# A two-layer attention and expert kernel: own values behind the last key transposes, the last layer norm's first half taken into expert 0, and two column sums and two layer norm copies moved from VectorE to ScalarE

## The chip, the core and the metric

The kernel runs on one core of a Trainium2 chip. Its engines are TensorE (PE; PEld is its weight load), VectorE (DVE), ScalarE (ACT), GpSimd (POOL) and SyncE (SP), which issues all DMAs. The metric is the device time of one execution in microseconds, lower is better, as the median of several runs.

## The reference

512 tokens (two sequences of 256) with 512 features go through two layers, in float32.

```python
# layer 0
x = x + matmul(fake_quant(layernorm(x)), fake_quant(ctx))      # per sequence, 8 bit
x = x + ffn(layernorm(x))        # 1792 hidden, NF4 weights: Wd(silu(Wg x) * (Wu x))
# layer 1
y = layernorm(x)
q = rms_norm(y @ Wq)             # 32 heads of 128
k = rms_norm(concat(ctx, y) @ Wk); v = concat(ctx, y) @ Wv     # 8 key/value heads, 512 + 256 keys
x = x + softmax(q k' / sqrt(128)) v @ Wo
y = layernorm(x)
x = x + shared(y) + sum over the top 2 of 16 experts           # 4 shared and 16 experts of 128 hidden
```

## The kernel before

Every engine has its own program (`@block.sync`, `gpsimd`, `scalar`, `tensor`, `vector`), written out by hand in the order in which it runs. Semaphores join them, each counted up by the instruction that it is named for (`v_hi`, `attn_added`). An engine runs strictly in its order, so all that stands behind a waiting instruction waits too. The work around the change is set by these five orders alone.

Most products are of split numbers: each operand has a high float16 part, copied by ScalarE (`copy`, L443; names in `_hi`), and a low one, the rest, subtracted by VectorE (names in `_lo` or `split`). `product` (L751) then issues three matmuls for each 128 rows of the contraction. A 128x512 result over four such steps is 12 matmuls. The big transposes are TensorE matmuls with an identity (L736, L741, L829).

The tiles are 128 tokens (TT = 4) or 128 context rows (CT = 8), with KD = 4 blocks of features. PSUM has eight banks of 128x512. The stages:

- Start (0 to 63 us): context values 0 to 5 are projected (`project_ctx_values`), and in between the quantised product of layer 0 is made, whose column sums (L791) go to `xn` by VectorE (L1255) and are used in the adds at L1264 and L1266. The second layer norm follows, its transposes, and the copies of these (`xnT32`, two by ScalarE, two by VectorE at L1318).
- NF4 layer (63 to about 290 us): 14 units in `pair`s. ScalarE makes curves of the codes (L504), VectorE combines them to float32 weights in six terms of two halves (`combine_term`, L1187), TensorE does gate and up (`gate_up`, L809) and down (`down`, L816). VectorE makes the hidden product in `activate` (L1274). Beside it, keys of the context are projected, normed and transposed. `split_weights` (L1193) makes the low part of the key weights, wanted by the first `project_keys`.
- Way into attention (about 290 to 338 us): for each own tile t, z = 8 + t: keys, values, key norm, key transposes (`transpose_keys`, then `keys_hi`, L536, and `keys_lo`, L1289); with the last tile the queries of heads 0 to 3, whose sums of squares TensorE makes by matmuls with ones (`sum_squares`, L913 and L914). `query_out` makes the high part of a query and its two squares; its squares wait until the sums of the query before have been read from the buffer (`q_sumsq`).
- Attention (338 to 775 us): 8 groups of 16 steps (4 heads x 4 tiles). A step is scores (L975, L976), row maximum (L1407), its product (L1416), exponential (L684), high part (ScalarE) and low part (GpSimd, L437), and a DMA transpose of the probabilities (L372). Outputs follow 8 and more steps later: `attend`, `out_hi` and `out_lo` (L1426), `project_out` and `add_attention` (L1434). The weights of the next groups come by `load_wq` and `load_wo` and are split at L1361 and L1367.
- Way out (775 to 801 us): the last outputs, the last layer norm in two halves (`layernorm_steps`, here a generator whose steps are dealt out between the adds), its transposes, copies (L443) and low parts (L1353), and `expert_in(0, 0)`.
- Experts (801 to 959 us): 20 experts, `expert_in` and `expert_out` on TensorE, `expert` on ScalarE and on VectorE (hidden product L1531, weights' low part L1439, adds L1525), with the router of `route` between the first ones.

The output projections of all tiles alternate between two banks, and each waits for the add before the last one:

```python
wait_past(pe, attn_added, GROUP * S + h - 1)
product(PROJ[h % 2], ..., (h,), o_projected)
```

## Time and profile before

| | |
|---|---|
| median of 3 runs | 964.33 us (963.97 to 965.97) |
| the profiled execution's own time | 961.18 us |
| its span | 959.0 us |
| mean granted clock of TensorE | 0.99 |
| TensorE busy | 887.4 us, 93% |
| VectorE busy | 764.8 us, 80% |
| ScalarE busy | 636.8 us, 66% |
| GpSimd busy | 220.2 us, 23% |

The page describes the profiled execution. A busy share is an average over all stages; which engine a stage waits for is read from the timeline and the waits. Times of the timeline count from the start of the span. A wait for several semaphores is put down to the one that came last.

### The profile page before, as it was taken

Reading aid. Unit: us, or ns where it says so; the run is one execution under the profiler, and the core shown is the slowest. Engines: PE = TensorE matmul, PEld = TensorE weight load, DVE = VectorE, ACT = ScalarE, POOL = GpSimd, SP = SyncE. Lnnn points to the kernel's source line nnn. Section 1 sums busy time; section 2 is a strip of 40 time slices with the busy share of each in tenths; the row PEclk is TensorE's granted clock in tenths of the full one; section 3 lists DMA queues with packets and bytes.
Section 4 is the critical chain, followed back from the end, with each engine's and each line's share of the span. In section 5 each row is a group of like instructions: output and inputs, shape, how many; then the busy total and the mean of one; then the engine's idle time right before and its main releaser. Section 6 shows DMA issues by size and latency. Waiting matters only on the chain.

```text
span 959.0 us, 14228 instructions
## 1 busy us (share of the span) xinstructions
PE 887.4 (93%) x4248; PEld 422.0 (44%) x4248; DVE 764.8 (80%) x1366; ACT 636.8 (66%) x936; POOL 220.2 (23%) x147
## 2 busy tenths in 40 slices
PE   2898999999999878999999999999999879999998
PEld 1443444444454434444544444454544334444443
DVE  7999999999585567888788788878778876777776
ACT  6766989897276578777787777877777815333331
POOL 0000000000000035545445454454545500000000
PEclk9999999999999979999999999999999998999999
DMA  8532343342110039886877677678669762233301
GB/s 328 172 94 84 114 132 101 101 126 66 44 66 1 0 76 188 137 165 140 175 156 157 126 166 157 127 162 162 127 131 184 150 180 66 99 100 113 111 4 44
DMA packets 222212, 115.86 MB, mean 121 GB/s; under 512 B 203232, under 2 KB 203232, under 8 KB 222176
## 3 DMA queue, kind: packets, MB, share of 16 engines
q1 hardware_dynamic: 222176, 115.41, 51.0%
q8 instruction: 19, 0.31, 0.1%
q14 instruction: 17, 0.14, 0.0%
HBM read 64.01 MB, written 1.05 MB: 68 GB/s over the span
## 4 chain that ended last, share of the span: by engine, by line
issue 58%; POOL 21%; PE 17%; DVE 2%; ACT 1%; DMA 1%; POOLq 0%; SPq 0%; DVEq 0%; ACTq 0%
POOL arena L437 21%; PE psum L751 17%; ACT arena L443 1%; DMA arena<-wo 1%; DVE arena L1434 0%; DVE arena L1525 0%; POOLq L436 0%; DVE arena L1156 0%; SPq L372 0%; ACT arena L684 0%; DVE arena L1367 0%; DVE row_max L1407 0%; DVE bn L1139 0%; DVE arena L1426 0%; DVE arena L1534 0%
## 5 line engine op out<-in xcount | busy, mean ns | idle before, releaser
L751 PE MATMUL psum<-arena 128*128 128x512 f16 x2640 | 601.2, 381 | 31.9 <-DVE arena L1361 8.9
L751 PEld LDWEIGHTS psum<-arena 128*128 128x128 f16 (+1 forms) x2640 | 254.8, 98 | 345.3 <-issue 48.5
L437 POOL TENSOR_TENSOR arena<-arena 128x768 f16<-128x768 f32 x128 | 218.7, 1709 | 549.3 <-ACT arena L443 549.3
L443 ACT ACTIVATE arena<-arena 128x768 f16<-128x768 f32 (+2 forms) x220 | 193.4, 898 | 100.7 <-DVE arena L1531 72.5
L684 ACT ACTIVATE arena<-psum,neg_max,rq_now 128x768 f32<-128x768 f32 x128 | 126.9, 991 | 83.0 <-DVE neg_max L1416 81.4
L1407 DVE TENSOR_REDUCE row_max<-psum 128x1 f32<-128x768 f32 x128 | 122.1, 954 | 50.4 <-PE psum L976 49.5
L1187 DVE SCALAR_TENSOR_TENSOR arena<-arena 128x768 f32<-128x768 f32 x168 | 148.4, 952 | 2.3 <-ACT arena L504 2.2
L975 PE MATMUL psum<-arena 128*128 (+1 forms) x384 | 133.4, 383 | 1.3 <-ACT arena L684 1.1
L504 ACT ACTIVATE arena<-arena,curve_b 128x1536 f32<-128x1536 int32 (+1 forms) x84 | 127.8, 1566 | 5.2 <-DVE arena L1187 4.4
L443 ACT ACTIVATE arena<-psum 128x512 f16<-128x512 f32 (+3 forms) x126 | 72.6, 585 | 73.6 <-PE psum L751 62.5
L976 PE MATMUL psum<-arena 128*128 (+1 forms) x384 | 105.5, 275 | 0.0
L809 PE MATMUL psum<-arena 128*128 128x512 f32 x224 | 98.5, 593 | 2.6 <-DVE arena L1187 2.6
L1434 DVE SCALAR_TENSOR_TENSOR arena<-psum,inv_sum,arena 128x512 f32<-128x512 f32 x128 | 95.4, 745 | 4.6 <-PE psum L751 2.6
L809 PEld LDWEIGHTS psum<-arena 128*128 128x128 f32 x224 | 42.5, 190 | 56.2 <-issue 51.9
L1439 DVE SCALAR_TENSOR_TENSOR arena<-arena 128x1536 f16<-128x1536 f32 x20 | 35.1, 1757 | 35.2 <-ACT arena L443 35.2
L975 PEld LDWEIGHTS psum<-arena 128*128 (+1 forms) x384 | 37.6, 98 | 45.6 <-ACT arena L684 3.5
L1525 DVE SCALAR_TENSOR_TENSOR arena<-psum,combine,arena 128x512 f32<-128x512 f32 x80 | 54.3, 744 | 0.0
L816 PE MATMUL psum<-arena 128*128 128x512 f32 x112 | 51.0, 598 | 1.3 <-DVE arena L1274 1.3
L976 PEld LDWEIGHTS psum<-arena 128*128 (+1 forms) x384 | 37.7, 98 | 14.2
L1416 DVE TENSOR_SCALAR neg_max<-row_max,rq_now 128x1 f32<-128x1 f32 x128 | 27.4, 214 | 6.4 <-DVE rq_v L1382 1.2
L1367 DVE SCALAR_TENSOR_TENSOR arena<-arena 128x1024 f16<-128x1024 f32 x16 | 20.2, 1260 | 15.1 <-ACT arena L443 15.1
L816 PEld LDWEIGHTS psum<-arena 128*128 128x128 f32 x112 | 20.7, 190 | 24.3 <-issue 20.1
(125 smaller groups left out, 550.5 us busy)
## 6 DMA issues: line engine op xcount, KB each, us to landing
arena<-experts SPq DMA_DIRECT2D x20, 768.0 KB, 4.4
arena<-codes SPq DMA_DIRECT2D x14, 768.0 KB, 6.1
arena<-absmax SPq DMA_DIRECT2D x28, 384.0 KB, 5.0
arena<-wq SPq DMA_DIRECT2D x8, 1024.0 KB, 6.2
arena<-wo SPq DMA_DIRECT2D x16, 512.0 KB, 4.5
arena<-ctx_t SPq DMA_DIRECT2D x2, 1024.0 KB, 10.7
arena<-wv SPq DMA_DIRECT2D x2, 1024.0 KB, 12.8
arena<-ctx SPq DMA_DIRECT2D x2, 1024.0 KB, 15.0
```

What stands on the lines that cost most here:

```text
L437: pool.tensor_tensor(lo, probs[n % 2], hi, ALU.subtract).then_inc(probs_split, 1)
L443: nc.scalar.activation(o, i, ACT.Copy, scale=scale).then_inc(done, 1)
L504: nc.scalar.activation(target[name], source[name], ACT.Abs if name == "bend" else ACT.Square, scale=CURVES[name][0], bias=curve_b[:, f:f + ...
L684: nc.scalar.activation(probs[n % 2], SCORE[n % 2], ACT.Exp, scale=rq_now[:, h * TT + s:h * TT + s + 1], bias=neg_max[:, n % 4:n % 4 + 1], ...
L751: m = nc.tensor.matmul(o, lhs(a, k), rhs(b, k), start=first and n == 0, stop=last and n == total - 1)
L809: m = nc.tensor.matmul(o, w0[b][:, c + k * P:c + (k + 1) * P], xnT32[:, k, :], start=k == 0, stop=k == KD - 1)
L816: m = nc.tensor.matmul(DOWN[t], h0[b][:, t * P:(t + 1) * P], w0[b][:, 2 * D:3 * D], start=first, stop=True, skip_group_check=True)
L975: nc.tensor.matmul(o[:, 0:CTX], q, key_head(KTc[kb], g, b * CTX, CTX), start=p == 0, stop=p == parts - 1)
L976: m = nc.tensor.matmul(o[:, CTX:KEYS], q, key_head(KTl[kb], g, b * (KEYS - CTX), KEYS - CTX), start=p == 0, stop=p == parts - 1)
L1187: vec.scalar_tensor_tensor(o[:, r], in0[:, r], scalar, in1[:, r], op0, op1).then_inc(terms_combined, 1)
L1407: return step.did(vec.tensor_reduce(row_max[:, c], SCORE[n % 2], AX, ALU.max))
L1434: vec.scalar_tensor_tensor(x_res[:, s, :], PROJ[h % 2], inv_sum[:, c:c + 1], x_res[:, s, :], ALU.mult, ALU.add)\
```

## The change

It has three places.

1. Start: the two column-sum copies go from VectorE to ScalarE, ahead of the key weight copies; ScalarE makes all four layer norm copies; VectorE splits the key weights behind unit 1's terms instead of ahead of them.
2. Way into attention: the values of the last own tile are projected behind the last key transposes, which take the banks KV0 and KV1 instead of GATE and UP. The sums of squares of queries 0 to 2 move accordingly. The splits of the next group's query weights (`wq_lo(1, ...)`) come ahead of the first row maximum, and the last values' low parts behind them.
3. Way out: the last tile's four projections have a bank each and wait less (`TAIL_BANKS`). The first half (256 tokens) of the last layer norm is done earlier in VectorE's order, transposed apart, copied twice by ScalarE (float32 to `early32` and float16), and its low part is made by GpSimd. Experts 0 and 1 are multiplied in halves of 256 tokens (`expert_in_half`). Expert 1 is loaded at step 10 of the last group instead of 15, and its weights are split at step 17 instead of at the end.

```diff
-        KEY_BANKS = ((bank[0], bank[1]), (bank[2], bank[3]), (bank[0], bank[1]), (bank[2], bank[3]), (KV0, KV1), (GATE, UP))
+        KEY_BANKS = ((bank[0], bank[1]), (bank[2], bank[3]), (bank[0], bank[1]), (bank[2], bank[3]), (KV0, KV1), (KV0, KV1))
...
+        TAIL_BANKS = (bank[5], bank[4], bank[6], bank[7])
...
+        EARLY, LATE = slice(0, TOK // 2), slice(TOK // 2, TOK)
...
-                    if n == STEPS - 1 and last:
+                    if n == 10 and last:
                         load_expert(1, 1)
...
+            for k in range(KD):
+                pool.wait_ge(early_copied, k + 1)
+                pool.wait_ge(early_hi, k + 1)
+                pool.tensor_tensor(xnT[1][:, k, EARLY], early32[:, k, :], xnT[0][:, k, EARLY], ALU.subtract).then_inc(early_lo, 1)
...
             ctx_values_hi(0)
+            for b in range(NB):
+                act.wait_ge(colsum_done, b + 1)
+                copy(xn[:, b, :], bank[4 + b], qp[:, 2:3], colsum_read)
             act.wait_ge(wk_loaded, 16)
...
-            for k in range(0, KD, 2):
+            for k in range(KD):
                 act.wait_ge(ln_transposed, k + 1)
                 copy(xnT32[:, k, :], LN_BANK0[k], 1.0, ln_hi)
...
-                values_hi(z, own_values(0, t), (GATE, UP))
+                else:
+                    values_hi(z, own_values(0, t), (GATE, UP))
...
             keys_hi(z, key_tile(0, z), KEY_BANKS[TT + 1])
             wq_part(1, 0)
             wq_part(1, 1)
+            values_hi(z, own_values(0, TT - 1), (GATE, UP))
...
             probs_high(KVH - 1, STEPS - 1)
+            expert_hi(1, 1)
             for n in range(STEPS, LAST):
                 S = due(KVH - 1, n, OUT)
                 if S is not None:
                     out_hi(S, (n - OUT) // GROUP)
-            expert_hi(1, 1)
+            for k in range(KD):
+                act.wait_ge(early_transposed, k + 1)
+                copy(early32[:, k, :], LN_BANK2[k][:, EARLY], 1.0, early_copied)
+                copy(xnT[0][:, k, EARLY], LN_BANK2[k][:, EARLY], 1.0, early_hi)
             for k in range(KD):
                 act.wait_ge(ln_transposed, 2 * KD + k + 1)
-                copy(xnT[0][:, k, :], LN_BANK2[k], 1.0, ln_hi)
+                copy(xnT[0][:, k, LATE], LN_BANK2[k][:, LATE], 1.0, ln_hi)
...
-            def transpose_ln(banks, normed, early=0, of=xn):
-                pe.wait_ge(x_normed, normed + (early or TT))
+            def transpose_ln(banks, normed, tiles=range(TT), of=xn, done=ln_transposed):
+                pe.wait_ge(x_normed, normed + tiles[-1] + 1)
                 for k in range(KD):
-                    for t in range(early):
-                        nc.tensor.transpose(banks[k][:, t * P:(t + 1) * P], of[:, t, k * P:(k + 1) * P], ident[:, :])
-                if early:
-                    pe.wait_ge(x_normed, normed + TT)
-                for k in range(KD):
-                    for t in range(early, TT):
+                    for t in tiles:
                         m = nc.tensor.transpose(banks[k][:, t * P:(t + 1) * P], of[:, t, k * P:(k + 1) * P], ident[:, :])
-                    m.then_inc(ln_transposed, 1)
+                    m.then_inc(done, 1)
...
                         project_queries(h, Q0_BANK[h])
-                    sum_squares(0, 0)
-                pe.wait_ge(v_hi, 2 * z)
-                pe.wait_ge(v_split, 2 * z)
-                project_values(z, own_rows(t), (GATE, UP))
-                if t == TT - 1:
-                    sum_squares(0, 1)
                     pe.wait_ge(k_copied, 2 * z + 2)
+                if t < TT - 1:
+                    pe.wait_ge(v_hi, 2 * z)
+                    pe.wait_ge(v_split, 2 * z)
+                    project_values(z, own_rows(t), (GATE, UP))
                 transpose_keys(z - 1, KEY_BANKS[t + 1], (z - 1) % 2)
+            sum_squares(0, 0)
             for h in range(2, GROUP):
                 queries_read(h - 1)
                 project_queries(h, Q0_BANK[h])
+                if h == 2:
+                    sum_squares(0, 1)
+            pe.wait_ge(k_hi, 2 * z)
+            pe.wait_ge(k_split, 2 * z)
+            transpose_keys(z, KEY_BANKS[TT + 1], z % 2)
+            pe.wait_ge(v_hi, 2 * z)
+            pe.wait_ge(v_split, 2 * z)
+            project_values(z, own_rows(TT - 1), (GATE, UP))
             sum_squares(0, 2)
-            pe.wait_ge(v_hi, 2 * z + 2)
-            pe.wait_ge(v_split, 2 * z + 2)
-            transpose_keys(z, KEY_BANKS[TT + 1], z % 2)
             for done in (k_hi, k_split):
...
-                wait_past(pe, attn_added, GROUP * S + h - 1)
+                tail = isinstance(S, int) and S == KVH * TT - 1
+                if not tail or h >= 2:
+                    wait_past(pe, attn_added, GROUP * S + h - (3 if tail else 1))
...
-                product(PROJ[h % 2], lambda a, k: OT[s % 2][a][:, k, :], lambda b, k: w_o[b][:, k, :], (h,), o_projected)
+                o = TAIL_BANKS[h] if tail else PROJ[h % 2]
+                product(o, lambda a, k: OT[s % 2][a][:, k, :], lambda b, k: w_o[b][:, k, :], (h,), o_projected)
...
                     if first and n == 1:
+                        pe.wait_ge(v_hi, 2 * (CT + TT))
+                        pe.wait_ge(v_split, 2 * (CT + TT))
                         next_queries(1, 0, range(2))
                         next_queries(1, 0, (2,))
...
-            pe.wait_ge(probs_ready, KVH * STEPS)
-            transpose_ln(LN_BANK2, 3 * TT, early=2, of=xn_last)
...
+            def expert_in_half(e, tokens, done=(None, None), wait_for=lambda k: None):
+                for j in range(2):
+                    product(bank[4 + 2 * e + j][:, tokens], lambda a, k: e_w[e][a][:, k * 2 * P + j * P:k * 2 * P + (j + 1) * P],
+                            lambda b, k: xnT[b][:, k, tokens], range(KD), done[j], wait_for=wait_for if j == 0 else lambda k: None)
...
-            expert_in(0, 0)
+            def early_expert(e):
+                pe.wait_ge(ew_hi, e + 1)
+                pe.wait_ge(ew_split, e + 1)
+                expert_in_half(e, EARLY, wait_for=early_split)
+            pe.wait_ge(probs_ready, KVH * STEPS)
+            transpose_ln(LN_BANK2, 3 * TT, range(2), xn_last, early_transposed)
+            pe.wait_ge(attn_added, STEPS * KVH - 2)
+            early_expert(0)
+            pe.wait_ge(early_hi, KD)
+            transpose_ln(LN_BANK2, 3 * TT, range(2, TT), xn_last)
+            pe.wait_ge(attn_added, STEPS * KVH)
+            early_expert(1)
+            expert_in_half(0, LATE, (e_gate_done, e_up_done), late_split)
             route()
-            expert_in(1, 1)
+            expert_in_half(1, LATE, (e_gate_done, e_up_done))
...
             for b in range(NB):
-                dve.wait_ge(colsum_done, b + 1)
-                vec.tensor_scalar(xn[:, b, :], bank[4 + b], qp[:, 2:3], None, ALU.mult).then_inc(colsum_read, 1)
                 for t in range(2 * b, 2 * b + 2):
...
+                if not with_keys:
+                    split_weights(wk32, w_k, wk_hi, wk_split)
                 norm = key_rms(i - 1) if with_keys else iter(())
                 for d in range(TERMS):
...
-            for k in range(1, KD, 2):
-                dve.wait_ge(ln_transposed, k + 1)
-                vec.tensor_copy(xnT32[:, k, :], LN_BANK0[k]).then_inc(ln_ready, 1)
...
-            split_weights(wk32, w_k, wk_hi, wk_split)
...
-            def ln_lo(done, banks):
+            def ln_lo(done, banks, tokens=slice(0, TOK)):
                 for k in range(KD):
-                    dve.wait_ge(ln_hi, done + k + 1)
-                    vec.tensor_tensor(xnT[1][:, k, :], banks[k], xnT[0][:, k, :], ALU.subtract).then_inc(ln_ready, 1)
-            ln_lo(2, LN_BANK1)
+                    dve.wait_ge(ln_hi, KD + done + k + 1)
+                    vec.tensor_tensor(xnT[1][:, k, tokens], banks[k][:, tokens], xnT[0][:, k, tokens], ALU.subtract).then_inc(ln_ready, 1)
+            ln_lo(0, LN_BANK1)
...
-                values_lo(z, own_values(0, t), own_values(1, t), (GATE, UP))
+                else:
+                    values_lo(z, own_values(0, t), own_values(1, t), (GATE, UP))
                 keys_lo(z - 1, key_tile(0, z - 1), key_tile(1, z - 1), KEY_BANKS[t + 1])
             run(query_rms(0, 0))
             for h in range(2, GROUP):
                 query_lo(0, h, Q0_BANK[h])
             keys_lo(z, key_tile(0, z), key_tile(1, z), KEY_BANKS[TT + 1])
+            wq_lo(1, 0)
+            wq_lo(1, 1)
+            values_lo(z, own_values(0, TT - 1), own_values(1, TT - 1), (GATE, UP))
...
+                o = TAIL_BANKS[h] if isinstance(S, int) and S == KVH * TT - 1 else PROJ[h % 2]
...
-                    if first and n == 0:
-                        wq_lo(1, 0)
-                        wq_lo(1, 1)
...
                 if n == STEPS + 4:
                     dve.wait_ge(attn_added, STEPS * KVH - 2 * GROUP)
-                if n > STEPS + 4:
-                    for _ in range(3):
+                if n in (STEPS + 4, STEPS + 5):
+                    for _ in range(6):
                         next(front, None)
-                if n == LAST - 2:
+                if n == STEPS + 6:
                     run(front)
+                if n == STEPS + 1:
+                    expert_lo(1, 1)
+                if n == LAST - 5:
                     dve.wait_ge(attn_added, STEPS * KVH - GROUP)
                     next(back)
             dve.wait_ge(attn_added, STEPS * KVH)
             run(back)
-            ln_lo(2 + KD, LN_BANK2)
-            expert_lo(1, 1)
+            ln_lo(KD, LN_BANK2, LATE)
```

On VectorE at the start, between the layer norm copies and the third term of unit 1 (L1187 is a half of a term, L1193 a quarter of the key weights' split, L1199 values' low parts), before:

```order
L1187 SCALAR_TENSOR_TENSOR arena<-arena 128x768 [waits terms_combined,absmax_loaded]
L1199 SCALAR_TENSOR_TENSOR arena<-psum,arena 128x512 [waits v_hi] x4
L1193 SCALAR_TENSOR_TENSOR arena<-arena 128x1024 [waits wk_hi] x4
L1327 TENSOR_TENSOR w_qk<-norm_in 128x1 [waits norms_loaded]
...
L1331 SCALAR_TENSOR_TENSOR r_w_lo<-rw,r_w_hi 128x64 [waits dve_step]
```

and after it (the same lines are now L1223, L1229, L1235; L1308 is the hidden product of unit 0):

```order
L1223 SCALAR_TENSOR_TENSOR arena<-arena 128x768 [waits terms_combined]
L1235 SCALAR_TENSOR_TENSOR arena<-psum,arena 128x512 [waits v_hi] x4
L1359 TENSOR_TENSOR w_qk<-norm_in 128x1 [waits norms_loaded]
L1363 SCALAR_TENSOR_TENSOR r_w_lo<-rw,r_w_hi 128x64 [waits dve_step]
...
L1308 SCALAR_TENSOR_TENSOR arena<-psum,arena 128x512 [waits up_done,gate_activated]
L1223 SCALAR_TENSOR_TENSOR arena<-arena 128x768 [waits terms_combined] x4
L1235 SCALAR_TENSOR_TENSOR arena<-psum,arena 128x512 [waits v_hi] x2
L1223 SCALAR_TENSOR_TENSOR arena<-arena 128x768 [waits terms_combined,absmax_loaded]
L1223 SCALAR_TENSOR_TENSOR arena<-arena 128x768 [waits terms_combined]
L1229 SCALAR_TENSOR_TENSOR arena<-arena 128x1024 [waits wk_hi] x4
```

The L1229 row, four instructions, now stands behind the last term of unit 1 and ahead of unit 2.

On ScalarE ahead of the first exponential (L620 and L621 are a query's squares, L536 the keys' high part, L684 the exponential), before:

```order
L443 ACTIVATE arena<-psum 128x512 [waits q_projected]
L620 ACTIVATE q_sq_hi<-psum 128x512 [waits q_sumsq]
L621 ACTIVATE arena<-psum 128x512
L536 ACTIVATE arena<-psum,w_qk 128x4x128 [waits k_transposed] x2
L443 ACTIVATE arena<-arena 128x1024 [waits q_projected,wq_loaded] x2
L684 ACT_TABLE_LOAD
```

and after it:

```order
L452 ACTIVATE arena<-psum 128x512 [waits q_projected]
L632 ACTIVATE q_sq_hi<-psum 128x512 [waits q_sumsq]
L633 ACTIVATE arena<-psum 128x512
L545 ACTIVATE arena<-psum,w_qk 128x4x128 [waits k_transposed] x2
L452 ACTIVATE arena<-arena 128x1024 [waits q_projected,wq_loaded] x2
L452 ACTIVATE arena<-psum 128x512 [waits v_projected] x2
L697 ACT_TABLE_LOAD
```

The values' copies moved behind the query weights; the last keys' copies still stand behind the squares that wait for `q_sumsq`, and on TensorE the sums that count it up now stand behind the values:

```order
L840 MATMUL psum<-ident,arena 128x128 [waits k_normed,k_split,k_hi]
L840 MATMUL psum<-ident,arena 128x128 x7
L762 MATMUL psum<-arena 128x512 [waits v_split,v_hi]
L762 MATMUL psum<-arena 128x512 x23
L923 MATMUL psum<-ones_hi,q_sq_hi 128x1 [waits sumsq_read,sq_split,q_squared]
```

On TensorE at the way out, from the first transposes of the last layer norm to the router, before:

```order
L736 MATMUL psum<-ident,arena 128x128 [waits x_normed,probs_ready]
L736 MATMUL psum<-ident,arena 128x128 x7
L741 MATMUL psum<-ident,arena 128x128 [waits x_normed]
L741 MATMUL psum<-ident,arena 128x128 x7
L751 MATMUL psum<-arena 128x512 [waits ln_hi,ln_ready,ew_split,ew_hi]
```

and after it:

```order
L752 MATMUL psum<-ident,arena 128x128 [waits x_normed,probs_ready]
L752 MATMUL psum<-ident,arena 128x128 x7
L762 MATMUL psum<-arena 128x256 [waits early_hi,ew_split,early_lo,ew_hi,attn_added]
...
L762 MATMUL psum<-arena 128x256 x14
L752 MATMUL psum<-ident,arena 128x128 [waits x_normed,early_hi]
L752 MATMUL psum<-ident,arena 128x128 x7
L762 MATMUL psum<-arena 128x256 [waits early_hi,ew_split,early_lo,ew_hi,attn_added]
...
L762 MATMUL psum<-arena 128x256 [waits ln_ready,ln_hi]
L762 MATMUL psum<-r_w_hi,arena 128x16
```

Expert 0's early half stands between the two groups of transposes, expert 1's early half and expert 0's late half behind them.

## Rows read from the trace of the kernel before

**Rows 1.** The page's busy times, TensorE: us, share of the span, instructions.
```profile
PE 887.4 (93%) x4248; PEld 422.0 (44%) x4248; DVE 764.8 (80%) x1366; ACT 636.8 (66%) x936; POOL 220.2 (23%) x147
```
**Rows 2.** The timeline, 26 to 98 us: start us, duration us, engine, line, operation, [idle before]
```profile
28.95 3.90 ACT L443 ACTIVATE arena<-arena 128x1024 f16<-128x1024 f32 x4
...
31.55 0.75 DVE L1255 TENSOR_SCALAR arena<-psum,qp 128x512 f32<-128x512 f32 x1
...
33.64 10.52 PE L751 MATMUL psum<-arena 128*128 128x512 f16 x48
...
45.72 1.97 PE L741 MATMUL psum<-ident,arena 128*128 128x128 f32 x16 [1.56 <-DVE arena L1156]
...
47.53 15.70 PE L751 MATMUL psum<-arena 128*128 128x512 f16 x72
...
49.24 1.68 ACT L443 ACTIVATE arena<-psum 128x512 f32<-128x512 f32 x3
...
64.51 4.62 DVE L1193 SCALAR_TENSOR_TENSOR arena<-arena 128x1024 f16<-128x1024 f32 x4
...
79.97 10.51 DVE L1187 SCALAR_TENSOR_TENSOR arena<-arena 128x768 f32<-128x768 f32 x12
...
81.84 7.13 PE L809 MATMUL psum<-arena 128*128 128x512 f32 x16 [2.65 <-DVE arena L1187]
...
94.00 3.60 PE L816 MATMUL psum<-arena 128*128 128x512 f32 x8
```
**Rows 3.** The timeline, 334 to 347 us, the way into attention.
```profile
334.50 1.27 ACT L536 ACTIVATE arena<-psum,w_qk 128x512 f16<-128x512 f32 x2
...
335.86 1.40 DVE L1289 SCALAR_TENSOR_TENSOR arena<-psum,w_qk,arena 128x512 f16<-128x512 f32 x2
...
337.36 0.16 PE L913 MATMUL psum<-ones_hi,q_sq_hi 128*128 128x1 bf16 x1 [2.93 <-DVE arena L1289]
...
339.69 0.96 DVE L1407 TENSOR_REDUCE row_max<-psum 128x1 f32<-128x768 f32 x1 [2.43 <-PE psum L976]
...
340.91 2.35 DVE L1361 SCALAR_TENSOR_TENSOR arena<-arena 128x1024 f16<-128x1024 f32 x2
...
343.07 1.69 POOL L437 TENSOR_TENSOR arena<-arena 128x768 f16<-128x768 f32 x1 [340.93 <-ACT arena L443]
...
343.18 1.61 DVE L1110 TENSOR_SCALAR rq_next<-rq_v 128x8 int32<-128x8 int32 x1
...
346.74 0.99 ACT L684 ACTIVATE arena<-psum,neg_max,rq_now 128x768 f32<-128x768 f32 x1 [3.75 <-DVE neg_max L1416]
...
346.77 0.38 PE L975 MATMUL psum<-arena 128*128 128x512 f16 x1
```
**Rows 4.** The timeline, 781 to 841 us, the way out of attention.
```profile
781.67 0.81 PE L751 MATMUL psum<-arena 128*128 128x512 f16 x3 [0.87 <-DVE arena L1434]
...
784.88 1.64 DVE L1434 SCALAR_TENSOR_TENSOR arena<-psum,inv_sum,arena 128x512 f32<-128x512 f32 x2
...
791.59 1.97 PE L741 MATMUL psum<-ident,arena 128*128 128x128 f32 x8 [4.21 <-DVE arena L1156]
...
800.67 0.69 DVE L1531 SCALAR_TENSOR_TENSOR arena<-psum,arena 128x512 f32<-128x512 f32 x1 [3.58 <-PE psum L751]
...
840.04 10.15 PE L751 MATMUL psum<-arena 128*128 128x512 f16 x46 [1.90 <-DVE arena L1525]
```
**Rows 5.** Busy times by stretch: us, length, PE, PEld, DVE, ACT, POOL busy, granted clock, DMA.
```profile
336.00:337.00 1.00, 0.00 (x0) 0.00 (x0) 1.00 (x2) 1.00 (x2) 0.00 (x0) 0.50 0.00 0
...
346.00:347.00 1.00, 1.00 (x6) 0.46 (x5) 0.91 (x4) 0.26 (x1) 0.00 (x0) 0.92 0.99 192
...
348.00:352.00 4.00, 2.00 (x11) 0.91 (x10) 2.93 (x5) 3.97 (x7) 1.64 (x1) 1.00 0.09 19
...
790.00:791.00 1.00, 0.00 (x0) 0.00 (x0) 0.89 (x5) 0.00 (x0) 0.00 (x0) 0.50 0.00 0
```
**Rows 6.** The chain of waits (first row) and the DMA issues, 735 to 785 us (second).
```profile
753.93 4.84 DMA arena<-wo
...
arena<-experts SPq DMA_DIRECT2D x4, 768.0 KB, 6.9
```

23 lines of the change are left out of this document (13 added, 10 removed).

## The prediction, made blind

> **What bounds the kernel now.** I read the page first: TensorE is busy for 93% of the span [rows 1], so only places where it idles, or runs at its lower clock, can give time back. Then the timeline by engine around the three places that the diff touches.
>
> **Start of the program** [rows 2]. The reader should see two TensorE waits on VectorE: 1.56 us ahead of the transposes of the second layer norm (45.72), and 2.65 us ahead of the second gate/up product (81.84), whose weights VectorE finishes only after the 4.62 us in which it splits the key weights (64.51).
>
> **Way into attention** [rows 3]. TensorE idles 2.93 us ahead of the first scores (337.36), until VectorE has the low half of the last own keys. Then the second exponential starts only at 346.74, since VectorE first splits the query weights of the next group (2.35 us) and then holds one four-element operation for 1.61 us.
>
> **Way out of attention** [rows 4]. TensorE and VectorE alternate over the last four output projections (0.87 us of idle time at 781.67), then TensorE waits 4.21 us for the last two tiles of the layer norm. Expert 0's hidden product is done at 800.67. The last wait of weight is at 840.04 (1.90 us, on an add of VectorE); behind it TensorE runs with almost none to the end.
>
> **Clock** [rows 5]: 1.00 is 2.4 GHz, 0.50 is 1.2 GHz. It was down at 336 and at 790, in both long idle times, and came back shortly before or in the microsecond from 346.
>
> **The change part by part, start of the program.** VectorE loses the two column-sum copies: 0.75 us each and the gap behind each, 0.87 + 0.84 = 1.7 us by the distance to the next operation. Its layer norm ends at 44.0 instead of 45.7, but TensorE has own work until 33.64 + 10.52 = 44.16, so the transposes start at 44.2: 1.5 us earlier. ScalarE takes the column sums while it waits for them, so its key weight copies (28.95) start only behind the second sum, for which TensorE is done at about 32.1 (31.55 is VectorE's first copy): 3.8 us later. A wait for the value projections (until 44.2) absorbs that. It now makes four layer norm copies instead of two, at 1.68 / 3 = 0.56 us each from 49.24, to 51.5. TensorE wants them when value projection 3 is done, 44.2 + 1.8 + 24 x 0.218 (15.70 / 72) = 51.2: 0.2 to 0.3 us of new wait. Gate/up 0 starts 1.3 us earlier.
>
> The split of the key weights moves from ahead of unit 1's weights to behind them: 4.62 us out of VectorE's path to 81.84, where TensorE waited 2.65. That wait goes; gate/up 1 starts at 77.9, 3.9 us earlier. What is late next: the split now stands ahead of unit 2. VectorE began unit 2 at 81.73 (two halves of 10.51 / 12 = 0.88 us behind 79.97), and now begins it at 77.1 to 77.3 + 4.62, about 81.9. The hidden product of unit 1, five terms (10 x 0.88 us) and 0.6 us later, is ready at 91.3. TensorE has projected the values by 77.9 + 7.1 + 5.2 = 90.2, so it waits 1.1 us, and the down product starts at 91.3 instead of 94.00. From there TensorE sets the pace, as before: **-2.7 us**, bounds -1.3 (only the first part holds) and -4.0 (no new wait).
>
> **Way into attention.** The 24 matmuls of the last value tile (24 x 0.219 = 5.2 us) leave the middle of this stretch and go behind the last key transposes, into the idle time. Counting TensorE's work on from the last queries 0 and 1 (24 + 24 matmuls behind its last own key tile, to 318.7): transposes, query 2, query 3, transposes (to 326.8), values to 332.1. Only then comes the third group of sums of squares. But ScalarE's last query waits for these sums, and the copy of the last keys is queued behind it: squares 332.4 to 333.5, keys 1.27 us to 334.8, VectorE's low half 1.40 us to 336.2. Attention starts at 336.4 instead of 337.57. TensorE's wait is now one of 4.0 us, with a low clock as near 790.
>
> The bigger part comes behind it. The two query weight splits (2.35 us) and the value halves now run ahead of the first maximum, in time in which VectorE idled (2.43 us ahead of 339.69), so the first exponential stays at 341.1. Ahead of the second, the 2.35 us are gone, and the small operations run ahead of GpSimd's first subtraction (343.07): 1.61 - 0.17 = 1.4 us. It starts at about 343.4, 3.3 us earlier. TensorE must by then have 12 matmuls of next queries done: from 340.4, 2.6 us at full clock, 5.1 at half, against 346.77 before for its next scores. The chain gains 3.3 by ScalarE and at least 1.3 by TensorE: I take **-2.6 us**, bounds -1.1 (the start alone) and -3.8.
>
> **Way out.** The last four projections now have four banks, so TensorE does them back to back (782.1 to 784.6). VectorE does the front layer norm in two bunches and finishes it at 781.3, which delays the low half of the last outputs by 1.1 us; its four last adds (1.64 / 2 = 0.82 us each) end at 787.5 instead of 787.8. So the last layer norm is hardly earlier: 791.3. Expert 1's split (1.5 times the key weights' 4.62 / 4 us each: 1.7 us) and ScalarE's copy ahead of it move to the time around 770, where both engines wait for TensorE's products: no cost, and up to 1.7 us if that cover failed.
>
> Into the wait of 4.21 us goes expert 0's product for the first 256 tokens, 24 matmuls at half of 0.218 = 0.11 us. It needs eight ScalarE copies and four GpSimd subtractions of 128x256, which no row shows: a copy between 0.28 (half of 0.56) and 0.56 us, I take 0.33, nearer the half; a subtraction between 0.57 (a third of the 1.69 us for 128x768) and 1.69 us, I take 0.6, since the work is a third. They are done at about 788.9, the product at 790.3. At the upper bounds, GpSimd's fourth would come at 793 and hold TensorE 1.7 us beyond 791.3.
>
> Behind the late transposes (1.0 us at full clock, against 1.97): expert 1's early half 2.6 us, expert 0's late half 2.6 us, 0.1 to VectorE's start: 797.6, against 800.67, so -3.0. One loss: VectorE's small operations of the last layer norm (from 788.3) meet GpSimd's subtractions. Beside GpSimd's 1.69 us an operation that takes 0.17 took 1.61 [rows 3]. I put 0.3 us for it. The Trainium skill ("SBUF — State Buffer", section "SBUF: two separate sides") says that VectorE and GpSimd take that pair exclusively for a whole instruction, the loser blocking, also where a VectorE operation reads two SBUF inputs. By that rule the loss would be up to one whole subtraction and the sum 0.3 us smaller; the trace agrees, by the 1.61 us above.
>
> From 800.67 to 840 VectorE's and ScalarE's own chain (router, weight splits, adds) decides, as the wait of 1.90 us at its end shows, so what TensorE gains beyond VectorE is trimmed: **-2.7 us**, bounds -0.7 and -3.5.
>
> Loading expert 1 at step 10 instead of 15 puts 768 KB (6.9 us to landing) among the probability transposes and behind the load of wo (4.84 us, on the chain) [rows 6]. The transposes of steps 11 to 15 are wanted 4 us or more behind their landing, and wo is issued first: 0, bound +1.5 for wo.
>
> **Sum:** 2.7 + 2.6 + 2.7 = 8.0 us. The profiled execution took 961.18 us, so 953.2 by its own time; it lies 3.15 under the median of 964.33, and against that I forecast **956.3 us**.
>
> **Rivals.** *A, the clock falls on the way out too*: between 785.7 and 791.3 TensorE works 2.6 us in 24 pieces. For: it fell after 2.6 us of idle time near 790. Against: it stayed at 1.00 from 348 to 352 with half the time idle [rows 5]. Then the late transposes and expert 1's early half run at 1.2 GHz: gain 0.7 instead of 2.7, 958.3 us.
>
> *B, the way into attention gives nothing*: the 4.0 us idle time and a clock that stays low until the next scores eat it. 964.33 - 5.4 = 958.9 us. For: before, the clock needed 9 us to return (337.4 to 346.4).
>
> *C, slower*: the early load of expert 1 is served between wo's packets. wo then lands up to 6.9 us later, all of it on the chain, and the transposes of the last tile up to 2 us late: 8.9 against 8.0, 965.2 us. It decides once wo lands over 8 us later, that is in over 12.8 us instead of 4.84. Against: wo is issued 2 us ahead.
>
> *D, the changed order gives nothing* (same engines, gains returned by the loops): 964.3 us. Against: TensorE is the bound [rows 1].
>
> **How the numbers follow.** Forecast 0.60, A 0.14, B 0.16, C 0.05, D 0.05. The measurement of this kernel tells about 0.2% (1.9 us) from no change. Forecast, A and B are faster: 0.90; D same: 0.05; C slower: 0.05. The range takes A and B, and at the other end most of the bounds of the three terms (11.3 together): 953.0 to 961.0.
>
> **What would show it.** Right: no TensorE wait ahead of gate/up 1, one of about 1.1 us ahead of the second down product; one wait of about 4 us, on VectorE's key halves, ahead of the first scores, at a low clock; the second exponential within 3 us of the first; the wait for the last layer norm near 1 us at clock 1.00. Wrong: a granted clock of 0.50 behind the late transposes (A), TensorE's scores of step 2 no earlier than 9 us behind the first (B), ScalarE waiting over 4 us for wo in the last group (C).

## The result, and the profile after

The changed kernel takes **949.35 us** (median of 4 executions, 949.04 to 950.06) against 964.15 us (963.71 to 965.97) for the kernel before beside it: ratio 0.9847, 95% interval 0.9832 to 0.9861. The forecast was 956.3 us, range 953.0 to 961.0: the direction was right, the size too small. The profiled execution took 949.14 us (span 947.4, mean granted clock 0.996), against 961.18 us before: 12.0 us less, where the forecast had 8.0 (11.6 of them in the span, 0.4 around it). So 4.0 us of the miss are in the profiled executions; another 2.8 us is that the medians lie 14.8 us apart, further than the profiled executions. The 0.4 us come with the third part: time and span differ by 1.7 to 1.8 us in every execution of the changed kernel and of x3, which has that part alone, and by 2.1 to 2.2 us in every one of the kernel before and of x1, x2 and x4, which lack it. No run shows why.

The page's busy times, to set beside [rows 1]:
```profile
span 947.4 us, 14347 instructions
...
PE 885.4 (93%) x4296; PEld 425.6 (45%) x4296; DVE 760.9 (80%) x1362; ACT 639.9 (68%) x948; POOL 222.9 (24%) x151
```
TensorE has 48 matmuls more (for experts 0 and 1, 24 matmuls of 512 columns each became 48 of 256) and is busy 2 us less.

**Start.** Timeline of the changed kernel, 24 to 97 us, against [rows 2]:
```profile
32.77 3.89 ACT L452 ACTIVATE arena<-arena 128x1024 f16<-128x1024 f32 x4
...
44.07 1.97 PE L752 MATMUL psum<-ident,arena 128*128 128x128 f32 x16
...
51.41 10.53 PE L762 MATMUL psum<-arena 128*128 128x512 f16 x48 [0.19 <-ACT arena L452]
...
77.00 4.62 DVE L1229 SCALAR_TENSOR_TENSOR arena<-arena 128x1024 f16<-128x1024 f32 x4
...
77.26 7.03 PE L820 MATMUL psum<-arena 128*128 128x512 f32 x16
...
90.96 3.70 PE L827 MATMUL psum<-arena 128*128 128x512 f32 x8 [1.50 <-DVE arena L1308]
```
The wait of 2.65 us ahead of gate/up 1 is gone (77.26, was 81.84); the split of the key weights now stands at 77.00, and the new wait of 1.50 us ahead of the second down product comes of it: unit 1's hidden product (L1308) stands on VectorE behind unit 2's first terms, and so behind the split.

**Way in.** Timeline, 326 to 344 us, and the clock, against [rows 3, 5]:
```profile
328.67 0.60 ACT L632 ACTIVATE q_sq_hi<-psum 128x512 bf16<-128x512 f32 x1 [5.48 <-PE psum L924]
...
332.31 2.35 DVE L1393 SCALAR_TENSOR_TENSOR arena<-arena 128x1024 f16<-128x1024 f32 x2
...
332.50 0.16 PE L923 MATMUL psum<-ones_hi,q_sq_hi 128*128 128x1 bf16 x1 [3.87 <-DVE arena L1323]
...
334.58 1.28 DVE L1235 SCALAR_TENSOR_TENSOR arena<-psum,arena 128x512 f16<-128x512 f32 x2
...
335.78 0.95 DVE L1443 TENSOR_REDUCE row_max<-psum 128x1 f32<-128x768 f32 x1
...
336.50 3.71 PE L762 MATMUL psum<-arena 128*128 128x512 f16 x12
...
337.11 0.99 ACT L697 ACTIVATE arena<-psum,neg_max,rq_now 128x768 f32<-128x768 f32 x1 [2.04 <-DVE neg_max L1452]
...
339.11 0.99 ACT L697 ACTIVATE arena<-psum,neg_max,rq_now 128x768 f32<-128x768 f32 x1
...
339.15 1.64 POOL L441 TENSOR_TENSOR arena<-arena 128x768 f16<-128x768 f32 x1 [337.00 <-ACT arena L452]
...
339.18 1.64 DVE L1159 SCALAR_TENSOR_TENSOR rq_t<-rq_t 128x8 f32<-128x8 f32 x1
...
340.05 0.38 PE L988 MATMUL psum<-arena 128*128 128x512 f16 x1
```
```profile
334.00:338.00 4.00, 4.00 (x13) 1.75 (x12) 3.80 (x12) 1.96 (x2) 0.00 (x0) 0.50 0.00 0
...
338.00:339.00 1.00, 1.00 (x5) 0.37 (x4) 0.96 (x3) 0.97 (x3) 0.00 (x0) 0.78 0.00 0
```
The reader should see the chain of the last wait: ScalarE waits 5.48 us for the third sums of squares, so the last keys come late, and TensorE idles 3.87 us. Yet the second exponential follows the first by 2.00 us, where 5.71 us lay between them before: the splits of the query weights (2.35 us) stand ahead of both. They and the value halves (1.28 us) now stand ahead of the first row maximum (335.78), which no longer waits for the scores as it did by 2.43 us [rows 3]: the first exponential has become VectorE's.

**Way out.** Timeline, 774 to 831 us, and the clock, against [rows 4, 5]:
```profile
775.81 1.04 PE L752 MATMUL psum<-ident,arena 128*128 128x128 f32 x8
...
776.23 2.32 ACT L452 ACTIVATE arena<-psum 128x256 f32<-128x256 f32 x8 [4.71 <-PE psum L752]
...
777.03 2.56 POOL L446 TENSOR_TENSOR arena<-arena 128x256 f16<-128x256 f32 x4 [15.54 <-ACT arena L452]
...
777.85 3.69 PE L762 MATMUL psum<-arena 128*128 128x256 f16 x24 [1.00 <-DVE arena L1471]
...
782.57 1.06 PE L752 MATMUL psum<-ident,arena 128*128 128x128 f32 x8 [1.04 <-DVE arena L1192]
...
788.98 0.69 DVE L1567 SCALAR_TENSOR_TENSOR arena<-psum,arena 128x512 f32<-128x512 f32 x1 [4.13 <-PE psum L762]
...
828.34 3.04 PE L762 MATMUL psum<-arena 128*128 128x512 f16 x13 [1.89 <-DVE arena L1561]
```
```profile
780.00:782.50 2.50, 1.53 (x15) 1.12 (x12) 2.14 (x10) 0.00 (x0) 0.00 (x0) 1.00 0.00 0
```
One idle time of 4.21 us became two of 1.0, with the clock at 1.00 through both.

### The profile page after: what moved, and what is told of

It is laid out like the page before. It is cut to its first block, busy times and chain, and to the rows that moved or that the text cites. A ratio compares the mean times of both kernels' runs of the same rounds, so it can differ in the third digit from the quotient of the medians.

```text
span 947.4 us, 14347 instructions
## 1 busy us (share of the span) xinstructions
PE 885.4 (93%) x4296; PEld 425.6 (45%) x4296; DVE 760.9 (80%) x1362; ACT 639.9 (68%) x948; POOL 222.9 (24%) x151
## 4 chain that ended last, share of the span: by engine, by line
issue 58%; POOL 21%; PE 14%; DVE 4%; ACT 1%; DMA 0%; POOLq 0%; SPq 0%; DVEq 0%; ACTq 0%
POOL arena L441 21%; PE psum L762 13%; DVE arena L1561 1%; ACT arena L452 1%; DVE arena L1471 1%; DMA arena<-wo 0%; POOLq L440 0%; DVE arena L1476 0%; DVE arena L1567 0%; DVE arena L1570 0%; DVE bn L1175 0%; DVE arena L1192 0%; SPq L376 0%; ACT arena L697 0%; ACT L724 0%
## 5 line engine op out<-in xcount | busy, mean ns | idle before, releaser
L762 PE MATMUL psum<-arena 128*128 128x512 f16 (+1 forms) x2688 | 601.1, 376 | 30.3 <-DVE arena L1393 7.3
L762 PEld LDWEIGHTS psum<-arena 128*128 128x128 f16 (+1 forms) x2688 | 258.8, 98 | 338.8 <-issue 44.4
L1223 DVE SCALAR_TENSOR_TENSOR arena<-arena 128x768 f32<-128x768 f32 x168 | 148.3, 949 | 0.7 <-ACT arena L513 0.3
L452 ACT ACTIVATE arena<-psum 128x512 f16<-128x512 f32 (+5 forms) x136 | 74.7, 570 | 59.1 <-PE psum L762 49.7
```

Source lines behind the costliest of these rows:

```text
L452: nc.scalar.activation(o, i, ACT.Copy, scale=scale).then_inc(done, 1)
L762: m = nc.tensor.matmul(o, lhs(a, k), rhs(b, k), start=first and n == 0, stop=last and n == total - 1)
L1223: vec.scalar_tensor_tensor(o[:, r], in0[:, r], scalar, in1[:, r], op0, op1).then_inc(terms_combined, 1)
```

## The experiments

All are compared by five points of their own trace: the last sum of squares of own keys on VectorE (315.26 in the kernel before), the second exponential (346.74), the last exponential (766.44), expert 0's hidden product (800.67) and the end of the span (959.0). Each column says by how many us that stretch is longer or shorter than in the kernel before (start: up to the first point; way in, attention and way out: up to the next three; span: the whole). "Low" lists, in whole microseconds, where the granted clock stood at 0.50, apart from the last microseconds of the program. Columns and "low" are of the one profiled execution, the median is of all executions.

| run | start | way in | attention | way out | span | median (lowest to highest) | low at |
|---|---|---|---|---|---|---|---|
| before | 0 | 0 | 0 | 0 | 0 | 963.7 (960.9 to 967.1), 79 executions | 336-346, 790-797 |
| changed | -3.33 | -4.30 | -0.99 | -3.07 | -11.6 | 949.35 (949.04 to 950.06) | 332-339 |
| x1 head | -3.17 | 0.00 | +2.25 | -0.63 | -1.4 | 960.64 (957.25 to 962.52) | 334-337, 348-351, 791-795 |
| x2 entry | +0.08 | -4.29 | +0.68 | +0.61 | -2.9 | 958.79 (958.19 to 961.0) | 337-341, 348-351, 788-795 |
| x3 exit | +1.66 | -0.01 | +1.25 | -3.07 | -0.1 | 960.32 (957.57 to 963.01) | 83-87, 336-343, 353-356 |
| x4 head and entry | -3.42 | -4.30 | +1.90 | -0.74 | -6.5 | 955.02 (953.21 to 957.5) | 333-336, 353-356, 787-790 |
| x5 before, warm | +0.06 | -0.89 | +1.21 | -1.70 | -1.3 | 961.04 (959.48 to 962.42) | 350-354 |
| x6 changed again | -3.31 | -4.30 | +1.71 | -3.07 | -8.9 | 950.94 (949.36 to 951.87) | 332-336, 353-356 |
| x7 changed, warm | -3.24 | -4.29 | -1.09 | -3.07 | -11.6 | 951.86 (949.09 to 952.71) | none |
| x8 sums ahead | -3.45 | -7.51 | +2.65 | -3.07 | -11.3 | 949.40 (946.03 to 953.21) | 341-345, 352-355 |
| x9 weights only | +0.04 | -3.72 | -0.41 | +0.47 | -3.6 | 957.94 (957.56 to 959.97) | 336-343, 787-794 |
| x10 values only | +1.77 | -1.84 | -0.53 | +0.10 | -0.5 | 963.0 (960.68 to 964.21) | 83-87, 339-346, 790-796 |
| x11 no early work | -3.30 | -4.28 | -0.03 | -0.33 | -7.9 | 954.57 (953.0 to 955.21) | 332-339, 783-789 |
| x12 better, first try | -1.38 | -7.48 | -0.36 | -3.06 | -12.2 | 949.32 (948.12 to 952.81) | 119-122 |
| x13 changed, steps | -3.17 | -4.30 | -0.72 | -3.05 | -11.2 | 949.92 (949.45 to 950.67) | 333-336 |
| x14 before, all four | +1.59 | -0.90 | -0.03 | -1.69 | -1.0 | 960.56 (957.76 to 961.61) | 82-85 |
| x15 better | -3.24 | -6.49 | +1.81 | -3.05 | -10.9 | 948.18 (946.92 to 949.93) | 326-329 |

**The three parts alone (x1 to x4).** The edits are hunks of the change. x1: `split_weights` behind unit 1's terms, both `colsum_done` copies and all four layer norm copies on ScalarE. x2: `project_values`, `values_hi` and `values_lo` of the last tile behind `transpose_keys`, and
```diff
+            wq_lo(1, 0)
+            wq_lo(1, 1)
+            values_lo(z, own_values(0, TT - 1), own_values(1, TT - 1), (GATE, UP))
...
-                    if first and n == 0:
-                        wq_lo(1, 0)
-                        wq_lo(1, 1)
```
x3: TAIL_BANKS, the bunches of the layer norm, the early halves, `load_expert(1, 1)` at step 10 and its split at step 17. x4: x1 and x2 together.

> Only the start of the program is changed (column sums and layer norm copies on ScalarE, split of the key weights behind unit 1); the ways into and out of attention stay as before. Theory 1 (the trace of the changed kernel read part by part: 3.3 us at the start, 5.3 at the way in, 3.1 at the way out, and the last 3 us of the 14.8 come from the way in, because most executions of the kernel before hold TensorE's low clock longer there than the profiled one did): 964.2 - 3.3 = 960.9 us. Rival 2 (the last 3 us come from the way out): also 960.9. Rival 3 (the last 3 us belong to the start): 958. Profile: the second down product starts 3.0 us earlier behind a new wait of about 1.5 us, and from there on everything keeps a shift near 3.3 us.

> Only the way into attention is changed (last value tile behind the last key transposes, query weight splits and value halves ahead of the first maximum). Theory 1 (the extra 3 us come from the clock at the way in): 964.2 - 5.3 - 3.0 = 955.9 us, and of the two levels of the clock the low one lasts under 8 us here in every execution. Rival 2 (they come from the way out): 958.9. Rival 4 (the forecast was right in this part alone, and the 5.3 us need the earlier parts): 961.6. Profile: first exponential 1.5 us earlier, second over 4 us earlier, and the shift of GpSimd's subtractions grows from 4.3 at the start of attention to 5.3 at its end.

> Only the way out of attention is changed (four banks for the last projections, layer norm in two bunches, early halves of experts 0 and 1, expert 1 loaded at step 10). Theory 1: 964.2 - 3.1 = 961.1 us, with one wait of 1 us ahead of the late transposes at clock 1.00. Rival 2 (the extra 3 us come from here: most executions of the kernel before hold the low clock longer behind the last layer norm than the profiled one): 958.1.

> Start and way in changed, way out as before: the changed kernel without its third part. Theory 1: 964.2 - 3.3 - 8.3 = 952.6 us. Rival 2: 955.6. Rival 5 (the parts are not additive, the last 3 us appear only with all three): 955.6, while head, entry and exit alone give 960.9, 958.9 and 961.1.

Ratios: 0.9969 (0.9955 to 0.9983), 0.9957 (0.9941 to 0.9972), 0.9964 (0.9951 to 0.9976), 0.9916 (0.9896 to 0.9936). Their medians are 3.1, 5.0, 3.4 and 8.7 us below the 963.75 us of the kernel before. No part holds the missing 3 us: theory 1 wanted 955.9 for x2, rival 2 958.1 for x3, rival 3 958 for x1, and all three fall. Rival 5's numbers fit (960.9, 958.9, 961.1 and 955.6), but it names no cause. The columns point to one. Each part gives the same in every profile that has it unaltered: start -3.17 to -3.45, way in -4.3, way out -3.05 to -3.07. What varies is the rest. At the start it is +1.6 to +1.8 in three of the profiles with the old head, at the old way out +0.6 to -0.7 (the clock low for some 7 us there in the kernel before, x2, x9 and x10, for 3 to 4 in x1 and x4), and in attention -1.1 to +2.65. In attention every profile with a low stretch has a step of 1.4 to 2.1 us in the times of its exponentials at that stretch. In x3, at the start, behind the old wait of 2.65 us:
```profile
81.82 8.83 PE L815 MATMUL psum<-arena 128*128 128x512 f32 x16 [2.64 <-DVE arena L1213]
...
84.00:86.00 2.00, 2.00 (x4) 0.84 (x3) 2.00 (x3) 1.90 (x2) 0.00 (x0) 0.50 1.06 258
```
The same 16 matmuls took 7.13 us in the profile shown of before [rows 2]. So a low clock falls on busy time in one execution and not in another. The growth from 4.3 to 5.3 us inside attention that I expected of x2 did not come either: its attention column is +0.68.

**The clock alone (x5, x7).** Matmuls whose result nobody reads fill TensorE's waits; nothing else moves.
```diff
             transpose_keys(z, KEY_BANKS[TT + 1], z % 2)
+            for _ in range(12):
+                nc.tensor.matmul(bank[0], xnT[0][:, 0, 0:P], xnT[0][:, 0, :], start=True, stop=True)
...
                 if early:
+                    for _ in range(17):
+                        nc.tensor.matmul(bank[5], xnT[0][:, 0, 0:P], xnT[0][:, 0, :], start=True, stop=True)
```
That is x5. x7 has 15 of the first kind in the changed kernel, behind `sum_squares(0, 2)`.

> The kernel before, with 12 matmuls of 128x512 whose result nobody reads ahead of the wait for the last key halves, and 17 ahead of the wait for the last two tiles of the last layer norm; both fill idle time of TensorE and change no order. Theory 6 (part of the 14.8 us is the clock: in both places of the kernel before TensorE runs for 7 to 10 us at 1.2 GHz, and a stretch of 3.41 us at 0.50 in busy time costs 1.3 to 1.65 us, as the exponentials of the head-only and the exit-only run show at 347.6 and at 83.4): clock 1.00 behind both places, 963.8 - 2 (way in, the rest stays VectorE's) - 2.5 (way out) = 959.3 us, and a spread of its executions under 4 us instead of 6. Rival 7 (VectorE decides behind both places, the clock costs nothing): 963.5. Rival 8 (extra matmuls do not hold the clock): 0.50 behind both places as before, 963.8.

> The changed kernel with 15 matmuls of 128x512, whose result nobody reads, in its wait of 3.87 us ahead of the first scores. Theory 6: the clock stays at 1.00; the scores of step 2 start at about 338.3 instead of 340.05, but the second exponential is VectorE's and stays: 949.4 - 0.7 = 948.7 us. Rival (the clock decides there): 949.4 - 1.8 = 947.6. Rival 7 (no effect): 949.4.

x5, 961.04 us, ratio 0.9975 (0.9962 to 0.9988), against 959.3 expected: the clock held in both places and the executions lie within 2.9 us (those of the kernel before beside it within 5.5), but the way in gave 0.9 instead of 2 us and the way out 1.7 instead of 2.5. At the way in VectorE decides: with the clock at 1.00 from 336 to 346, TensorE is early and its next queries wait 1.65 us for VectorE's weight split. x7 says the same of the changed kernel (951.86 us, ratio 0.9879, 0.9859 to 0.9900; no faster than the 950.94 of the changed kernel beside it): clock 1.00 from the start to the last microseconds, way in -4.29 against -4.30. There rival 7 was right, and x6 and x13 agree, where the clock at the way in was low for half as long and the way in is -4.30 too. At the way out theory 6 was right in kind, with 1.7 us where it had 2.5:
```profile
787.59 3.83 PE L739 MATMUL psum<-arena 128*128 128x512 f16 x17
...
791.96 1.09 PE L743 MATMUL psum<-ident,arena 128*128 128x128 f32 x8 [0.54 <-DVE arena L1160]
...
786.00:796.00 10.00, 8.56 (x46) 4.62 (x47) 8.31 (x23) 3.35 (x5) 0.00 (x0) 1.00 0.01 2
```
**The changed kernel again (x6).**

> The changed kernel once more, in more executions. Theory 6a (its time of 949.4 us is the rule, because its order leaves TensorE no further idle time behind the one wait of 3.9 us): 949.4 us median, all executions within 1.5 us, clocks .996 or .997. Rival 9 (the few executions were fortunate in where the low clock fell; over many it spreads like the partial kernels, whose executions differ by 3 to 5.3 us): median 951 to 952, and up to 954.

950.94 us, ratio 0.9869 (0.9847 to 0.9891), executions over 2.5 us: rival 9 was nearer. The profiled one is the changed kernel with a low stretch where TensorE had waited 2.00 us for the next queries (the same six matmuls took 1.45 us in the first profile):
```profile
353.46 2.72 PE L762 MATMUL psum<-arena 128*128 128x512 f16 x6 [2.00 <-DVE arena L1407]
...
353.00:356.00 3.00, 2.54 (x7) 0.93 (x8) 1.99 (x4) 2.34 (x5) 1.49 (x1) 0.50 1.27 273
```
Its attention column differs from the first profile's by 2.70 us, the span by the same. The exponentials say where: 2.0 us by this stretch, the other 0.7 later, in steps at ScalarE's waits for wo.

**The way in, split (x9, x10).** x9 has only the two `wq_lo` lines of the diff above, x10 all of x2 but them.

> The kernel before, with one part of the way in: the two splits of the next group's query weights run ahead of the first maximum instead of behind it; the value tile stays where it was. Theory 10 (the 4.3 us that the whole way in gains at the second exponential are not a sum: the splits alone free VectorE, but TensorE's 12 matmuls of next queries at the low clock then decide the third exponential): first exponential unchanged at 341.0, second 3.3 to 3.8 us earlier (343.2), third only 1.3 us earlier (348.7 instead of 350.04); 963.5 - 1.3 = 962.2 us. Rival 11 (the forecast's picture, ScalarE and VectorE carry the gain): third exponential 3.3 us earlier, 960.2 us.

> The kernel before, with the other part of the way in: the last value tile behind the last key transposes; the splits of the query weights stay behind the first maximum. Theory 10: all exponentials about 1.5 us earlier at most, since the splits and the 1.6 us operations beside GpSimd still stand ahead of the second; 963.5 - 1.5 = 962.0 us. Rival 12 (the value tile alone fills the wait and keeps the clock, and that is the gain): over 3 us, 960.3 us. The two parts together gave 4.2 us, so by theory 10 their sum (2.8) falls short of it.

x9: 957.94 us, ratio 0.9942 (0.9921 to 0.9964). Its second exponential is 3.7 us earlier and its third 2.75 (347.29 against 350.04), more than the 1.3 of theory 10, since TensorE's 12 matmuls took 3.57 us and not 4.66. Rival 11 (960.2) was nearer than theory 10 (962.2), but the median lies 6.1 us under that of the kernel before, further than either. x10: 963.0 us, ratio 0.9989 (0.9974 to 1.0003), so its gain is not clear of noise; in the profile its way in is 1.84 us shorter (theory 10 said 1.5), and a low stretch at 83 took that back. So the parts make more than the whole, 3.7 + 1.8 against 4.3, not less as theory 10 had it: with both, VectorE does the weight splits (2.35 us) and the value halves ahead of the first maximum, and the first exponential gains 0.6 us instead of the 1.85 of x10. Most of the way in is VectorE's weight split. By the medians it is all of it (6.1 us for x9, 5.0 for x2, which has both; the intervals overlap), so no time measured here shows that moving the value tile adds anything.
```profile
341.39 3.57 PE L751 MATMUL psum<-arena 128*128 128x512 f16 x12
...
343.06 0.99 ACT L684 ACTIVATE arena<-psum,neg_max,rq_now 128x768 f32<-128x768 f32 x1
```
**The way out without its early work (x11).**
```diff
-            early_expert(0)
             pe.wait_ge(early_hi, KD)
             transpose_ln(LN_BANK2, 3 * TT, range(2, TT), xn_last)
             pe.wait_ge(attn_added, STEPS * KVH)
-            early_expert(1)
+            early_expert(0)
             expert_in_half(0, LATE, (e_gate_done, e_up_done), late_split)
             route()
+            early_expert(1)
```


> The changed kernel, but with the products of the first 256 tokens of experts 0 and 1 behind the late transposes, so that TensorE's wait for the last layer norm holds no work; banks, bunches and early copies stay. Theory 13 (of the 3.05 us at the way out, 1.7 are the clock that this work holds up, 1.35 its order): the clock falls in the wait of 5.7 us and stays low over the late transposes (1.97 us instead of 1.04); expert 0's hidden product is done at about 792.0 instead of 788.98, so all of the gain is gone: 950 + 2.7 = 952.7 us. Rival 14 (the banks and the earlier layer norm carry half of the gain): 951.5. Rival 15 (VectorE trims the way out anyway): 950.

954.57 us, ratio 0.9900 (0.9875 to 0.9926): way out -0.33 instead of -3.07. Theory 13 holds for the way out (2.74 us lost, 2.7 expected): the four banks and the bunched layer norm give 0.3 us by themselves. Its median is 1.9 us above the 952.7 expected, its profiled execution (953.0) 0.3.
```profile
783.58 1.94 PE L752 MATMUL psum<-ident,arena 128*128 128x128 f32 x8 [5.72 <-DVE arena L1192]
...
783.00:789.00 6.00, 5.42 (x26) 4.33 (x27) 2.14 (x5) 2.81 (x5) 0.00 (x0) 0.50 0.01 3
```
**Two tries at better (x8, x12).** x8:
```diff
             transpose_keys(z, KEY_BANKS[TT + 1], z % 2)
+            sum_squares(0, 2)
             pe.wait_ge(v_hi, 2 * z)
             pe.wait_ge(v_split, 2 * z)
             project_values(z, own_rows(TT - 1), (GATE, UP))
-            sum_squares(0, 2)
```
x12 is x8 with 7 unread matmuls each at steps 3 and 7 of the first group (as in x13 below), and the key split moved once more:
```diff
-                if not with_keys:
-                    split_weights(wk32, w_k, wk_hi, wk_split)
                 norm = key_rms(i - 1) if with_keys else iter(())
...
                 else:
+                    split_weights(wk32, w_k, wk_hi, wk_split)
                     ctx_values_lo(7)
```


> The changed kernel, with the third group of sums of squares ahead of the last value tile instead of behind it. Theory (the wait of 3.87 us comes from ScalarE, whose last query waits 5.48 us for these sums with the copy of the last keys queued behind it): that wait of ScalarE goes, TensorE's falls to about 1 us, the first exponential starts 2.6 us earlier, the clock stays at 1.00: 949.4 - 2.6 = 946.8 us. Rival (the value halves and weight splits on VectorE decide the first exponential): 949.2.

> A version that should beat both: the changed kernel with the third group of sums of squares ahead of the last value tile, the split of the key weights behind all of unit 2's terms, and 7 matmuls whose result nobody reads in each of the two waits of 2.00 us at steps 3 and 7 of the first group. Theory (the sums' move gives 3.3 us that stretches of low clock at steps 2 to 8 took back in most executions; the split's move removes the wait of 1.50 us ahead of the second down product): 946.0, the fastest execution of the kernel with the sums alone moved, - 1.4 = 944.6 us median, clock 1.00 until the end, executions within 1.5 us. Rival (VectorE is as late as TensorE at the start, so the split's move only shifts the wait): 946.0. Rival (the matmuls delay the queries and so the exponentials): 948.

x8: 949.40 us, ratio 0.9859 (0.9835 to 0.9884). The move does what was said and more, way in -7.51 against -4.30, ScalarE's wait 2.28 instead of 5.48 us; but two low stretches in attention cost 3.5 us in its profile (1.4 and 2.1). So its time is the rival's 949.2, but the rival's reason fails: the first exponential starts 3.3 us earlier. Its fastest execution is 946.03. x12: 949.32 us, ratio 0.9852 (0.9826 to 0.9879). The start is 1.9 us longer than in the changed kernel: the wait came back one unit later, with a low clock behind it, which is the first rival (946.0) and worse; the theory's 944.6 fails.
```profile
118.08 5.40 PE L827 MATMUL psum<-arena 128*128 128x512 f32 x8 [2.00 <-DVE arena L1311]
...
119.00:122.00 3.00, 3.00 (x5) 1.01 (x4) 3.00 (x5) 2.75 (x2) 0.00 (x0) 0.50 0.28 70
```
**What the spread is (x13, x14, x15).** These lines are x13, added to the changed kernel; with those of x5 they are x14, with those of x8 they are x15.
```diff
+                    if first and n in (3, 7):
+                        for _ in range(7):
+                            nc.tensor.matmul(bank[6], xnT[0][:, 0, 0:P], xnT[0][:, 0, :], start=True, stop=True)
```


> The changed kernel with 7 matmuls whose result nobody reads in each of TensorE's two waits at steps 3 and 7 of the first group, and nothing else changed. Theory 16 (the executions of the changed kernel differ by up to 3 us because in some a stretch of 0.50 falls on steps 4 to 9 of the first group, where TensorE idles 2.00 us for the next queries): no such stretch, median 949.1 us, executions within 1 us. Rival 17 (the spread has another cause, the stretch moves elsewhere): median 950.5 and the same spread.

> The kernel before with the matmuls that nobody reads in all four places: ahead of the last key halves, ahead of the last two tiles of the last layer norm, and at steps 3 and 7 of the first group. Theory 16: TensorE stays at 1.00 until the end and the kernel before takes 959.3 us in every execution, against a median of 963.1 to 964.0; then 4 to 4.5 us of the kernel before are the clock and its order costs 959.3 - 949.1 = 10.2 us against the changed one. Rival 17: 961.0 as with two places alone.

> A version that should beat both: the changed kernel with the third group of sums of squares ahead of the last value tile and with the matmuls at steps 3 and 7, but with the split of the key weights left where the change put it. Theory 18 (in the run with all three, moving the split only moved TensorE's wait of 1.50 us to 118.08, as one of 2.00 us with a low clock behind it, and cost 1.9 us): 946.1 us median. Rival 19 (the matmuls cost the attention what the clock gives back): 948.

x13: 949.92 us, ratio 0.9861 (0.9839 to 0.9883), no stretch at 353. Its five executions lie within 1.2 us, the four of x6 within 2.5; but the first four of the changed kernel lay within 1.0 us without any filling, and the median lies between the 949.1 of theory 16 and rival 17's 950.5, a little nearer to the latter. So that the stretch at 353 makes the spread of the changed kernel is likely (it cost 2.0 us in x6) and not shown. x14: 960.56 us, ratio 0.9969 (0.9956 to 0.9982), nearer to rival 17's 961.0 than to the 959.3 of theory 16, which was to hold in every execution: the fourth place, behind the wait of 2.65 us at 82, had no filling, and there its profile lost 1.6 us. Its fastest execution, 957.76 us at a mean clock of 0.999, is the kernel before with next to no low clock. x15: 948.18 us, ratio 0.9840 (0.9817 to 0.9864), 2 us above the expected 946.1, on rival 19's 948, and 1.7 us under x13 beside it. Rival 19's cause does not show: across the steps with the unread matmuls the exponentials keep their lead over the kernel before within 0.1 us, in x13 and in x15. It is the fastest of all, though with five executions each the intervals overlap. Its low stretch fell on the last value tile (way in -6.49 instead of -7.5), and in the seventh group ScalarE waited for wo for twice its usual time:
```profile
702.04 1.06 ACT L452 ACTIVATE arena<-arena 128x1024 f16<-128x1024 f32 x1 [3.83 <-DMA arena<-wo]
```
In the profiles of the kernel before and of the changed one this wait is 0.9 to 2.1 us in nearly every group, 1.80 and 1.86 us in this one. From there x15 runs 2.0 us later.

## Why the prediction was wrong

**Start: right in mechanism, 0.6 us too small.** Forecast 2.7, measured 3.3. Gate/up 0 came 1.29 us earlier (forecast 1.3) behind a wait of 0.19 (0.2 to 0.3). The second down product started at 90.96 (91.3) behind 1.50 us (1.1), which is 0.3 us of the difference. The other 0.3: the term left out waits of 0.2 to 0.4 us ahead of down products further on, which shrank or went as well.

**Way in: the step that failed, 1.7 us.** Forecast 2.6, measured 4.3, above the bound of 3.8. The prediction had 3.3 us by the second exponential on ScalarE and at least 1.3 us by TensorE's next scores, and took 2.6 between them. But TensorE's clock and its 12 matmuls did not hold the exponentials up (x7: 4.29 us at full clock), so the shift of the second exponential is the gain whole, and nothing is averaged. The shift itself was put too low as well, in two places. The first exponential was held fixed and moved by 0.6: VectorE, which now decides it, came to its splits 1.5 us earlier, not 1.1, and reached the first maximum 0.6 us earlier. And the gap between the two exponentials shrank by 3.7 (5.71 to 2.00): the prediction's own amounts for it, 2.35 for the splits and 1.4 for the small operations, make 3.75, but it put the second exponential at 343.4, which is 3.3. x9 measured 3.72. Rival B (a clock too low for the next scores) didn't come: the clock was low from 331.6 to 338.4, the 12 matmuls took 3.71 us, step 2's scores came 7.3 us behind the first ones, and x7 shows that even this low clock costs nothing. The last wait itself came as forecast, 3.87 us against 4.0, by the queued sums.

**Way out: right in mechanism, 0.4 us too small.** Forecast 2.7, measured 3.07, a copy every 0.29 us and a subtraction every 0.64 us (0.33 and 0.6 taken), hidden product 3.07 earlier. Nothing was trimmed behind it: the last wait is 1.89 us, as before. The 0.3 us for VectorE's small operations beside GpSimd was not lost either: GpSimd ended at 777.03 + 2.56 = 779.6, and they ran at 0.16 to 0.17 us from there. At the way in one did meet it (339.18, 1.64 us beside GpSimd's 1.64 us from 339.15), but the second exponential was already under way. The Trainium skill ("SBUF — State Buffer", section "SBUF: two separate sides") says that whichever of VectorE and GpSimd starts first on the ports that they share keeps them for its whole instruction, while the other waits. The trace agrees, by these two durations. What I had not seen is how much of this term is the clock: 1.7 us come from filling the wait with anything (x5), 2.7 of 3.07 from the early work (x11). Rival A is refuted, 1.00 throughout. Rival C too: ScalarE waited 1.91 us for wo in the last group, before 2.08. Rival D is refuted by all three parts.

**The expert load: 0, as forecast.** The three parts make 10.7 us; 1.0 us more came inside attention, where the change moves nothing but the load and the split of expert 1 near the end. It is not these: the lead of the exponentials over those of the kernel before grows from 7.6 to 8.5 us ahead of the last group, in steps at the waits for wo, and to 8.6 in it. I count it as variation, since profiles with the same order inside attention and no low stretch there have -0.03 (x11), -0.99 and -1.09 us (x7).

**From the profiled execution to the median: the other step that failed, and the larger, 2.8 us.** I subtracted the sum from a median that lay 3.15 us above the profiled time, as if that distance were the kernel's. It was luck of one execution: over 79 executions the kernel before took 960.9 to 967.1 us, median 963.7, so its profile was one of the fastest (four of the 79 were faster), without a low stretch at 82 or in attention. The changed kernel has no wait at 82, a clock of 1.00 at the way out, and so fewer places where the clock can fall: its eight executions took 949.0 to 951.9 us. Fastest against fastest, 960.9 and 949.0, the difference is 11.9 us, the one in the profiles. How the 14 us between the medians of all executions (963.7 and 949.8) divide is an estimate. With 957.76 us for the kernel before at full clock, which is one execution of x14, some 8.7 us are order and some 5 are clock (963.7 - 957.8 = 5.9 on the one side, 949.8 - 949.0 = 0.8 on the other); by the profiles of x14, less its 1.6 us at 82, and x7 the order is worth 9.4 us (958.6 - 949.14). Shown are its parts in the profiles; the executions without a profile show only their mean clock (0.985 to 0.993 before, 0.996 or 0.997 after), not where it fell. Nor is the clock all of the spread: thirteen executions of the kernel before with the same mean clock of 0.989 took 962.2 to 967.1 us. What else differed in them is open; a late load of wo, as in x15, is one candidate.

## What to carry to other kernels

Where a change moves several waits of one chain, follow it to the last point that it reaches and take that shift whole; don't average it with an earlier one. Before you add a gain to a median, look how far the executions of the kernel spread and what the profiled one lacked: here part of the spread was the clock falling behind TensorE's waits of 2 to 4 us, and with such a wait went the risk of a low clock on the work behind it. Moving a block of work out of one late engine's path only pays where that engine has idle time further on: the key split gained 3 us, with the copies of the start, by one move and lost 1.9 in the profile of the next.

## What the hardware showed

Behind the same wait, the granted clock fell in one execution and not in another: after the 2.00 us of idle time that ended at 353.4 it stayed at 1.00 in the first profile of the changed kernel and stood at 0.50 from 353 to 356 in the second. A low stretch on busy time cost 1.6 to 1.8 us in the fp32 products of the start (x3, x10, x14) and 1.4 to 2.1 us in attention, and nothing where VectorE was the later engine (x7). With matmuls whose results nobody read in the waits, the clock was 1.00 in them and behind them (786 to 796 in x5, the way in of x7), where it had been 0.50. And in x15 a single late load of wo, 3.83 instead of 1.86 us of waiting on ScalarE, cost 2.0 us of the whole.
